# Rope attention: heads laid out in 32 partitions each, products in row pairs, row maxima turned by a rounded unit matrix

## The diff under test

- Each head gets a strip of 32 partitions of its own (8 high, 8 low or high, 8 again, and one row for the maximum: 25 rows). Masked copies of k are gone. A unit is still 8 heads, now 2 strips times 4 groups: each of its two scores is 8 products of 24 or 25 rows and 128 columns, issued in turn on two strips and into two PSUM banks.
- VectorE writes the row maxima, spaced out, into a 128 x 512 tile that is otherwise zero; four products with a rounded unit matrix turn the maxima of two units at once, and VectorE adds the result to q (128 x 512) in place of ScalarE's copy into four rows.
- The second score runs three units behind the first instead of one, and weighing four units behind.
- Each rotated tile is written to DRAM in three transfers, the high parts ahead of the low ones, and read back in four. The order of the first four tiles is 0, 2, 1, 3. The low parts of tiles 6 and 7 move from VectorE to GpSimd, and GpSimd clears the tile of the maxima ahead of tile 4.
- In the grouped-query attention ScalarE's and VectorE's copies of the output are cut into four quarters, and GpSimd does the normalisation ahead of the split of the next output weights.
- The rows of the output weights are reordered to fit, and some buffers move.

```diff
         q_aug = r(8 * T).rearrange("p (g t) -> p g t", g=8)
-        k_msk = r(4 * 1024).rearrange("p (n g j t) -> p n g j t", n=4, g=2, j=4)
+        rw_raw = BF[:, 8 * T - RW:8 * T]
+        q_aug_now = r(2 * GL * S)
+        q_cur = q_aug_now.rearrange("p (s g t) -> p s g t", s=2, g=GL)
+        row_const = q_aug_now[:, 0:H]
+        K_all = BR[:].rearrange("p (g t) -> p g t", g=8)
         rw_hi_t, rw_lo_t = r(RW), r(RW)
+        gqa_in = BF
         f = carve(AF)
...
+        row_max = [w[:, 4 * D:6 * D].rearrange("p (g c) -> p g c", g=GL) for w in (rw_hi_t, rw_lo_t)]
...
+        def head_rows(v, x, rows):
+
+            at = 32 * (2 * v + x)
+            return slice(at, at + rows)
 
...
-                def write(t):
+                def write_hi(t):
+                    sp.wait_ge(rp_hi, 8 * a + t + 1)
+                    for s in (0, 2 if rot_place(t)[0] == "k" else 1):
+                        sp.dma_start(turned[t, :, HD * s:HD * s + HD, :], f32(rot[:, t % 4, 0])
+                                     ).then_inc(rp_wr[t % 2], 16)
+
+                def write_lo(t):
                     low, n = low_parts(t)
+                    s = 1 if rot_place(t)[0] == "k" else 2
                     sp.wait_ge(low, 4 * a + n)
-                    sp.dma_start(turned[t], f32(rot[:, t % 4])).then_inc(rp_wr[t % 2], 16)
+                    sp.dma_start(turned[t, :, HD * s:HD * s + HD, :], f32(rot[:, t % 4, 1])
+                                 ).then_inc(rp_wr[t % 2], 16)
 
                 def read(t):
                     side, u, m = rot_place(t)
-                    dst, arrived, parts = (K_all, k_in, (0, 0, 1)) if side == "k" else (f32(q_aug), q_in, (0, 1, 0))
-                    sp.wait_ge(rp_wr[t % 2], 16 * (4 * a + t // 2 + 1))
-                    for s, part in enumerate(parts):
-                        sp.dma_start(dst[32 * s:32 * s + 32, GL * m:GL * m + GL, half(u)],
-                                     turned[t, :, part, :].rearrange("(g r) t -> r g t", g=GL)
-                                     ).then_inc(arrived[u][m], 16)
-
-                write(0)
-                read(0)
-                write(1)
-                write(2)
-                read(1)
-                read(2)
-                for t in range(3, 8):
-                    write(t)
+                    if t == 0:
+                        sp.wait_ge(s_one, 8 * 16)
+                    if t == 2:
+                        sp.wait_ge(s_clear, 1)
+                    dst, arrived = (K_all, k_in) if side == "k" else (q_aug, q_in)
+                    sp.wait_ge(rp_wr[t % 2], 48 * (4 * a + t // 2 + 1))
+                    for j in range(4):
+                        sp.dma_start(f32(dst[32 * j:32 * j + ROWS, GL * m:GL * m + GL, half(u)]),
+                                     turned[t].rearrange("(g j) r t -> j r g t", j=4)[j]).then_inc(arrived[u][m], 16)
+
+                for t in (0, 2, 1, 3):
+                    write_hi(t)
+                    write_lo(t)
+                    read(t)
+                write_hi(4)
+                for t in range(4, 8):
+                    write_lo(t)
+                    if t < 7:
+                        write_hi(t + 1)
                     read(t)
...
             def rope(a, p):
                 if a > 0:
                     pool.wait_ge(x_out, 2 * p)
+                if a == 0:
+                    pool.memset(f32(q_aug), 0.0).then_inc(s_clear, 1)
                 pool.memset(v9[:, B * HEADS * 9:], 0.0)
                 pool.memset(v_heads[:, :, :, 8:9], 1.0).then_inc(v_one, 1)
 
@@ -524,22 +558,10 @@
                                        ALU.add).then_inc(rp_add, 1)
 
                 def rest(t):
+                    low, _ = low_parts(t)
                     pool.wait_ge(rp_hi, 8 * a + t + 1)
                     pool.tensor_tensor(rot[:, t % 4, 1, :], rot_a[t % 4], f32(rot[:, t % 4, 0, :]),
-                                       ALU.subtract).then_inc(rp_klo, 1)
-
-                def masked(w):
-                    b, c, v = unit(w)
-                    if w % 8 == 0:
-                        pool.wait_ge(k_in[b // 4][c], 48 * (a + 1))
-                    if w % UNITS >= 4:
-                        pool.wait_ge(st_mm, 2 * (w - 4) + 2)
-                    shape = [96, 2, 4, S]
-                    pool.tensor_tensor(k_msk[0:96, w % 4],
-                                       K_all[0:96, GL * c + 2 * v:GL * c + 2 * v + 2, b * S:b * S + S]
-                                       .unsqueeze(2).to_broadcast(shape),
-                                       col[0:96, 2:6].unsqueeze(1).unsqueeze(3).to_broadcast(shape),
-                                       ALU.mult).then_inc(km, 1)
+                                       ALU.subtract).then_inc(low, 1)
 
                 add(0)
                 rest(0)
@@ -547,17 +569,13 @@
                 rest(1)
                 add(2)
                 add(3)
-                masked(UNITS * a)
-                masked(UNITS * a + 1)
-                add(4)
-                rest(4)
-                masked(UNITS * a + 2)
-                add(5)
-                rest(5)
-                for i in range(3, UNITS):
-                    masked(UNITS * a + i)
-                    if i in (3, 5):
-                        add(6 + i // 5)
+                pool.wait_ge(v_mm, a + 1)
+                for w in row_max:
+                    c = pool.memset(f32(w), 0.0)
+                c.then_inc(m_clear, 1)
+                for t in range(4, 8):
+                    add(t)
+                    rest(t)
 
             def ffn(fi, p):
                 n, cb = FFN_CHUNKS[fi], CHUNK_BASE[fi]
@@ -647,9 +665,9 @@
                                 qw_s[:, s]).then_inc(qw_r, 1)
 
                 def head(g, s, first=False, qkv=True, o=True):
+                    norm(g)
                     if o and not first:
                         split_o(g + 1, 1 - s)
-                    norm(g)
                     if qkv:
                         split_qk(g + 2, s)
                     mx_round(g, s)
...
-                def own_heads(n):
-                    act.activation(k_msk[96:100, n], col[96:100, 8:12].unsqueeze(1).unsqueeze(3)
-                                   .to_broadcast([4, 2, 4, S]), ACT.Copy).then_inc(k_one, 1)
-
                 def rot_hi(t):
                     act.wait_ge(rp_add, 8 * a + t + 1)
                     if t >= 4:
-                        act.wait_ge(rp_wr[t % 2], 16 * (4 * a + t // 2 - 1))
+                        act.wait_ge(rp_wr[t % 2], 48 * (4 * a + t // 2 - 1))
                     act.activation(rot[:, t % 4, 0, :], rot_a[t % 4], ACT.Copy).then_inc(rp_hi, 1)
...
-                def max_row(w):
-                    b, c, v = unit(w)
-                    g = GL * c + 2 * v
-                    act.wait_ge(mt_mm, w + 1)
-                    act.activation(q_aug[96:100, g:g + 2, b * S:b * S + S],
-                                   PS[0:4, 7, 0:2 * P].rearrange("p (g t) -> p g t", g=2),
-                                   ACT.Copy).then_inc(mt_ok, 1)
...
-                act.wait_ge(rp_klo, 4 * (a + 1))
                 w0, n0 = UNITS * a, 16 * a
-                for i in range(UNITS + 1):
-                    w, n = w0 + i, n0 + i // 2
-                    if i % 2 == 0 and i >= 6:
-                        attn_hi(n - 3)
-                    if i >= 1:
-                        max_row(w - 1)
-                    if i % 2 == 1 and i >= 3:
-                        o_copy(n - 1)
-                    for g in range(2):
-                        if i >= 1:
-                            probs(w - 1, g)
+                for i in range(UNITS + 4):
+                    if i % 2 == 1 and i >= 9:
+                        attn_hi(n0 + (i - 9) // 2)
+                    if 3 <= i < UNITS + 3:
+                        for x in range(2):
+                            probs(w0 + i - 3, x)
+                    if i % 2 == 1 and i >= 5:
+                        o_copy(n0 + (i - 5) // 2)
                     if i in (3, 5):
                         rot_hi(6 + i // 5)
                 act.activation(exp_seed[:], col[:, 6:7], ACT.Sqrt)
-                o_copy(n0 + 15)
                 attn_hi(n0 + 14)
                 attn_hi(n0 + 15)
...
-                    for u in range(2):
-                        act.wait_ge(l_av, 2 * g + u + 1)
+                    for x in range(4):
+                        act.wait_ge(l_av, 4 * g + x + 1)
                         act.activation(
-                            lo_hi_t[:, :, half(u)].rearrange("p h (b t) -> p b h t", b=4),
-                            PS[:, 4 + 2 * u:6 + 2 * u, :].rearrange("p a (b h t) -> p (a b) h t", b=2, h=2),
+                            lo_hi_t[:, :, quarter(x)].rearrange("p h (b t) -> p b h t", b=2),
+                            PS[:, 4 + x, :].rearrange("p (b h t) -> p b h t", b=2, h=2),
                             ACT.Copy).then_inc(l_ohi, 1)
...
                 def score(w_):
                     b, c, v = unit(w_)
```

(198 more changed lines are left out.)

## The computation

```python
q = apply_axial_rope(layernorm(x) @ Wq, pos)      # 32 heads of 8 features
k = apply_axial_rope(ctx @ Wkv[:, :256], pos)
v = ctx @ Wkv[:, 256:]
p = softmax(q @ k.T * 8 ** -0.5)                  # 128 x 128 for each head and batch entry
x = x + (p @ v) @ Wout + bout
```

## Baseline

| | before |
|---|---|
| measured time, median of 3 | 1286.44 us |
| the profiled execution's own time | 1288.41 us |
| its span | 1286.6 us |
| TensorE busy | 1126.5 us, 88% |
| VectorE busy | 705.0 us, 55% |
| GpSimd busy | 662.7 us, 52% |
| ScalarE busy | 569.3 us, 44% |
| mean granted TensorE clock | 0.955 of full speed |

### Its profile

How to read it: one execution, slowest core, us unless ns; L and a number is a source line. 1 busy time by engine, 2 the same in 40 slices (tenths; PEclk the granted TensorE clock), 3 DMA queues, 4 the chain that set the end, 5 groups by cost and what they waited for, 6 DMA issues and landing times.

```text
span 1286.6 us, 19489 instructions
## 1 busy us (share of the span) xinstructions
PE 1126.5 (88%) x7164; PEld 905.4 (70%) x7164; DVE 705.0 (55%) x1156; ACT 569.3 (44%) x1032; POOL 662.7 (52%) x453
## 2 busy tenths in 40 slices
PE   3799989999789999965887699989879989999997
PEld 3577758888677888754775567767657766888886
DVE  3566543333458787787896655544546564233323
ACT  4367543333344344322222457643346754333333
POOL 1577224666334445433787567414267722666664
PEclk8899989999989999986898999989999999999999
DMA  3740013444201110010000550031073011333332
GB/s 94 197 132 2 19 43 86 115 114 114 90 21 44 55 33 33 13 37 0 1 1 1 151 162 16 2 95 41 17 205 108 2 34 48 115 108 106 107 107 78
DMA packets 42025, 88.32 MB, mean 69 GB/s; under 512 B 6976, under 2 KB 14144, under 8 KB 41696
## 3 DMA queue, kind: packets, MB, share of 16 engines
q1 hardware_dynamic: 41952, 87.33, 23.4%
HBM read 73.55 MB, written 13.76 MB: 68 GB/s over the span
## 4 chain that ended last, share of the span: by engine, by line
PE 72%; DVE 15%; POOL 5%; ACT 4%; issue 2%; DMA 0%; POOLq 0%; SPq 0%; DVEq 0%; ACTq 0%
PE PS L371 16%; PE PS L373 15%; PE PS L372 15%; PE PS L1129 7%; PE PS L1142 4%; PE PS L1112 3%; PE PS L1394 2%; PE PS L1150 2%; PE PS L1120 2%; DVE AF L340 1%; POOL AR L538 1%; POOL AF L523 1%; PE PS L1367 1%; DVE AR L1755 1%; DVE AF L341 1%
## 5 line engine op out<-in xcount | busy, mean ns | idle before, releaser
L371 PE MATMUL PS<-h_hi_t,AR 128*128 128x512 f32 x560 | 223.9, 400 | 18.0 <-ACT AF L767 11.7
L372 PE MATMUL PS<-h_lo_t,AR 128*128 128x512 f32 x560 | 221.3, 395 | 0.0
L373 PE MATMUL PS<-h_hi_t,AR 128*128 128x512 f32 x560 | 221.0, 395 | 0.0
L574 POOL TENSOR_TENSOR AR<-AF,AR 128x256 fp32r<-128x256 f32 (+1 forms) x122 | 129.2, 1060 | 177.3 <-ACT AR L839 145.7
L1732 DVE TENSOR_TENSOR AF<-AF,PS 128x512 f32<-128x512 f32 x98 | 67.4, 688 | 268.4 <-ACT AF L854 267.9
L538 POOL TENSOR_TENSOR AR<-AF,col 96x1024 fp32r<-96x1024 f32 x96 | 184.3, 1921 | 54.4 <-PE PS L1129 54.4
L581 POOL TENSOR_TENSOR AF<-AF 128x512 f32<-128x512 f32 x78 | 129.7, 1663 | 133.9 <-DVE AF L1732 124.2
L854 ACT ACTIVATE AF<-PS 128x512 f32<-128x512 f32 x106 | 63.6, 600 | 256.1 <-PE PS L373 256.1
L1595 DVE TENSOR_REDUCE AF<-PS 128x8 f32<-128x1024 f32 x96 | 117.5, 1224 | 88.2 <-PE PS L1112 88.1
L371 PEld LDWEIGHTS PS<-h_hi_t,AR 128*128 128x128 f32 x560 | 107.1, 191 | 44.5 <-ACT AF L767 13.0
L371 PE MATMUL PS<-AR 128*128 128x512 f32 x308 | 127.4, 414 | 7.6 <-POOL AR L574 4.9
(11 more groups left out here) (214 smaller groups left out, 2076.0 us busy)
## 6 DMA issues: line engine op xcount, KB each, us to landing
AF<-in_ffn_w SPq DMA_DIRECT2D x53, 256.0 KB, 4.1
AF<-cw_tab SPq DMA_DIRECT2D x52, 256.0 KB, 3.9
turned<-AF SPq DMA_DIRECT2D x24, 512.0 KB, 4.8
AF<-turned SPq DMA_DIRECT2D x36, 256.0 KB, 4.4
AR<-turned SPq DMA_DIRECT2D x36, 256.0 KB, 4.5
AF<-in_ffn_w SPq DMA_DIRECT2D x53, 128.0 KB, 2.0
AF<-in_gqa_w SPq DMA_DIRECT2D x8, 640.0 KB, 4.7
AF<-in_ffn_w SPq DMA_DIRECT2D x8, 384.0 KB, 3.1
```

The costliest lines, as they stand in the source:

```text
L371: pe.matmul(dst, wh, mh, start=start and i == 0, stop=False)
L372: pe.matmul(dst, wh, ml, start=False, stop=False)
L373: last = pe.matmul(dst, wl, mh, start=False, stop=stop and i == len(sides) - 1)
L574: pool.tensor_tensor(w_lo_t[:, s, part], src, f32(w_hi_t[:, s, part]), ALU.subtract).then_inc(lo, 1)
```

## Timing with the edit

New time over old: 1.109, so slower.

The changed kernel takes 1429.64 us (median of 4 runs, 1420.31 to 1432.47) against 1286.71 us before (4 runs, 1286.36 to 1289.59): a ratio of 1.109, with a 95% interval of 1.104 to 1.114. It is slower by 143 us, where 44 us less were forecast.

A forecast was written before the change was run, and what follows sets the result against it. TensorE was taken to bound the rope attention's loop. Savings of 37 us over 48 pairs, 3 us at the attentions' starts and drains and 4 us in the grouped-query attention summed to 44 us: 1242 us, range 1215 to 1275.

The forecast's parts named there:

- 44 us less: Whole kernel: the sum 37 + 3 + 4 us, so about 1242 us; faster was given 0.83.
- 37 us saved over 48: Loops of three rope attentions, 16 pairs each: minus 0.77 us for each pair, 37 us over 48 pairs.
- Strips overlap: Rope attention scores: row strips overlap in pairs as column strips do in the weighing; 8 products take about 0.52 us.
- The pair of 4.4 us: Rope attention loop: TensorE's time for a pair of units falls from 5.17 to about 4.4 us.
- VectorE, as forecast: Rope attention loop: two reductions of 1.22 us and some 1.5 us smaller work, 4.0 us a pair, just below TensorE.
- The way to the other side: Rope attentions: strips don't overlap, 32 products of 130 ns, pair about 6.4 us, kernel near 1335 us; slower 0.13.
- The start and the end of each attention: Rope attentions: masking gone and earlier q tile save 2 us each, 6 us, less about 1 us for each longer drain.
- The grouped-query attention: There GpSimd's splits no longer stand before the normalisation: an estimated saving of 4 us.

## Review

### Why the prediction was wrong

**The main cause.** The change made every product of the scores narrow, 24 or 25 rows of TensorE's 128, and TensorE lost half its clock for it: granted 0.50 (1.2 GHz) in nearly all of the loops of the three rope attentions, 1.00 (2.4 GHz) before. A pair of units (16 heads of one batch entry) went from 5.17 to 7.97 us, 134 us over 48 pairs, of 143 us lost. Two runs pin this to the rows. With all 128 rows in each product, everything else of the change kept, the clock was 1.00, a pair took 5.94 us and the kernel 1340.05 us. With 68 rows in those same products, and only that number changed, the clock was 0.50 and the kernel took 1558.57 us. And the strips of 24 and 25 rows ran at 1.00 when four products of 128 rows and 384 columns were added for each unit: 1381.29 us, against 1429.64 us without them.

**Busy time is not what counts.** In the changed kernel TensorE was busy for 39.74 of 40.00 us at clock 0.50, and in the run with two added full products for each unit it was busy for 9.80 of the 10.00 us before the clock fell. With 128 and with 68 rows in each score product it was busy for 50.00 of 50.00 us, at 1.00 and at 0.50. The Trainium skill, page "TensorE: Matmul & The Clock Gate", section "What's actually happening", says that a gate with two levels sets the clock by how busy the engine has been, and the page's section "Why this matters for your kernels" advises against idle gaps. The traces agree on two levels: the loops ran at 1.00 or at 0.50. They do not agree that a busy engine keeps the upper one: here the number of rows in the products decided, with next to no gap.

**The step that failed.** The prediction took its product times from a loop at clock 1.00 and carried that clock over to a loop with other products, without saying so. Every duration of TensorE in its sum (a pair of about 4.4 us, 37 us saved over 48) hangs on that, and the pair took 7.97 us at half the clock. TensorE's busy share gave no hint, 88% before and after; the question not asked was how much of the array the new products use.

**Strips overlap, as forecast.** Eight products on two alternating strips were put at 0.52 us. At clock 1.00, in the run with four added products, they took 0.59 us, 74 ns each, where the old second scores took 105 to 130 ns each (8 in 0.84 or 1.04 us). The Trainium skill, page "TensorE: Matmul & The Clock Gate", section "Why this matters for your kernels", says that products on distinct groups of 32 rows run concurrently, and that one of 32 rows alone takes as long as one of 128; the 74 ns agree with the first, and no run here shows the second. Overlapped as they were, the strips still lost the clock.

**The pair of 4.4 us was never seen, but the count behind it was about right.** No run had the change's loop at clock 1.00 for long without added products. Two bounds stand: half of the 7.97 us measured at half the clock is 3.98 us, and the pair of 6.70 us with four added products for each unit, less the 0.72 and 0.94 us of these, is 5.04 us. The trace of the changed kernel gives a closer estimate, from the time before its clock fell (L1113 is the first score, L1132 the second, L1121 the turn of the maxima by products):

```profile
73.39 0.33 PE L1113 MATMUL PS<-BR,AR 24*128 24x128 f32 x2
73.42 0.33 PE L1132 MATMUL PS<-AR,BR 25*128 25x128 f32 x2
...
73.80 0.27 PE L1132 MATMUL PS<-AR,BR 25*128 25x128 f32 x2
74.00 0.66 PE L1121 MATMUL PS<-ident_r,AR 128*128 128x128 f32 x4
```

Where a unit's first scores and another unit's second scores stand next to each other, on all four strips, their 16 products took 74.00 - 73.39 = 0.61 us at clock 1.00. In the run with four added products the other groups of a pair took 0.59 us each for the other first scores, the other second scores and the first turn of the output, 0.60 for the turn of the maxima, 0.57 for each of two weighings and 0.26 for the last turn. The sum is 4.38 us. By this estimate the forecast of 4.4 us would have been met if the loop had kept its clock. In part that would have been luck: eight products took more than the 0.52 us forecast, and the mixing of two units' products, which the forecast did not count, makes up for it.

**VectorE, as forecast.** It was put at 4.0 us for a pair, just below TensorE. It was busy for 32.81 of 68.14 us in the loop of the changed kernel, that is 3.84 us for a pair of 7.97.

**The way to the other side was the wrong one.** The prediction named strips that don't overlap, with 1335 us. They do overlap; the loss came from the clock, and the kernel took 95 us more than that.

**The start and the end of each attention.** 2 us were to be gained at each start. From the end of the phase before to the first score it was 27.2 us before and 31.2 us after in the second rope attention (708.8 to 736.0, and 749.0 to 780.2), and 29.3 and 31.4 us in the third; only in the first did it come earlier, at 51.9 instead of 53.5 us. GpSimd's masking is gone, but each tile now takes seven transfers instead of four. Whether these cost the time was not tried. At the end, about 1 us was to be lost for the longer lag. From the start of the last first score to the end of the third attention it was 14.8 us before and 25.5 us after, much of that at the lower clock. With 128 rows in each score product and the clock near 1.00 it was still 19.5 us (1090.9 to 1110.4). Of the 4.7 us more, 0.8 are the longer products of three units, so the lag itself cost about 4 us there, an estimate, in place of 1.

**The grouped-query attention.** 4 us were estimated for taking GpSimd's split of the weights from ahead of its normalisation, and the phase went from 226.5 to 219.9 us, 6.6 us less. What GpSimd waited for shows the new order: before, the split of the output weights (L628) stood in front and waited for ScalarE; after, the normalisation (L659) does and waits only for the reciprocals. Before and after, for that phase (us in total, times, longest):

```profile
POOL AR L628 <- ACT AR L945: 54.9, 6, 9.2
...
POOL AF L641 <- DVE AF L1858: 25.8, 2, 18.6
```

```profile
POOL AF L659 <- DVE AF L1874: 63.8, 8, 17.3
```

How much of the 6.6 us comes from this and how much from the output copied in quarters was not separated.

### What to carry to other kernels

Before cutting products down to few rows of the array, ask what share of the array the whole loop will then use, and not only how long each product takes: here 24 or 25 rows instead of 96 or 100 cost half of TensorE's clock in a loop in which it was busy for 39.74 of 40.00 us. A loop's product times are only good for another loop with the same granted clock, so a forecast should name the clock that it assumes and what may take it away. The sign in a profile is a high busy share with a granted clock of 0.50 and an untouched group, such as the weighing here, at nearly twice its time (1.01 us instead of 0.58).

### What the runs showed that was not expected

- TensorE's clock can be halved with the engine busy all the time, by the rows of its products: 0.50 with 68 rows in each score product, 1.00 with 128, at 50.00 of 50.00 us busy in both.
- Added work can shorten a kernel: with two full products more for each unit it took 1489.72 us, with four 1381.29 us. The first held the upper clock for 20 us longer in the first attention and then lost it, the second kept it (in 100:150, 50 us with TensorE busy for 49.23, it was 1.00).
- Products on four strips at once go faster than on two: 16 in 0.61 us at clock 1.00, 38 ns each, against 74 ns each for eight on two strips.
- Eight products of 128 rows took 0.84 to 1.04 us with their weights at clock 1.00, 105 to 130 ns each; with 130 ns for all, a pair had been put at 6.4 us or more, and it took 5.94.
